# One conditioned transformer block on one core: two steps of the first 28 attention units change places

## The diff under test

In the units 1 to 27 the job of the unit moves from the end of the unit to the place between the two score pairs, where the product with V of the unit before stood, and that product moves to the end of the unit. Unit 0 stays as it was. Only TensorE's program changes; the order of the work on ScalarE, VectorE, GpSimd and the queue of SyncE is the same.

```diff
@@ early_unit(n) @@
     scores(n, 0)
     max_scores(maxima[0])
     if n == 0:
         job_evacuated(("MT", 0, 0))
         transposes(1, 0, ps_j)
     else:
-        attend(n - 1)
+        job(job_at(n))
     scores(n, 1)
     for mp in maxima[1:]:
         max_scores(mp)
-    job(job_at(n))
+    if n == 0:
+        job(job_at(n))
+    else:
+        attend(n - 1)
```

## What the kernel has to compute

```python
def _attention(x, W_q, W_k, W_v, W_o):
    q = split(x @ W_q.T)
    k = split(x @ W_k.T)
    v = split(x @ W_v.T)
    attn = softmax(scale * einsum('bnqd,bnkd->bnqk', q, k), axis=-1)
    o = einsum('bnqk,bnkd->bnqd', attn, v)
    o = o.transpose(0, 2, 1, 3).reshape(b, l, dm)
    return o @ W_o.T
x = x + a_alpha * _attention(_ada_rmsnorm(x, t, attn_gamma_w, attn_beta_w), W_q, W_k, W_v, W_o)
x = x + f_alpha * _swiglu(_ada_rmsnorm(x, t, ffn_gamma_w, ffn_beta_w), gate_w, hidden_w, out_w, out_b)
# then a layernorm over the last axis with a tanh-conditioned bias
```

## Where the time went without the edit

| what | value |
|---|---|
| time, median of 3 runs | 747.97 us |
| the profiled execution's own time | 749.84 us |
| its span | 748.0 us |
| TensorE matmul busy | 711.1 us (95%) |
| VectorE busy | 532.3 us (71%) |
| ScalarE busy | 467.4 us (62%) |
| GpSimd busy | 392.2 us (52%) |
| TensorE, one product with V of a unit (`attend`) | 1.06 us |
| TensorE, from the first matmul of a Q or K job to the next score pair | 1.6 us |

### One profiled run, no edit

The page is one execution under the profiler, slowest core; times in us unless marked ns, Lnnn a source line. Parts: engine busy times, 40 slices in busy tenths (PEclk is TensorE's granted clock), DMA queues, the critical chain, the costliest instruction groups (busy, mean ns, idle before and its releaser), DMA issues.

```text
span 748.0 us, 17410 instructions
## 1 busy us (share of the span) xinstructions
PE 711.1 (95%) x6660; PEld 498.2 (67%) x6660; DVE 532.3 (71%) x797; ACT 467.4 (62%) x860; POOL 392.2 (52%) x493
## 2 busy tenths in 40 slices
PE   6798999898999999999999999999999999999995
PEld 5443434566777667767777677776777667679895
DVE  4787787776577867777677877778677776336765
ACT  4467777775566766676667756676667655753431
POOL 4364242552367553876267553775267454872533
PEclk9789999999999999999999999999999999999998
DMA  7667657355353654265354655255353720332210
GB/s 229 172 226 238 208 162 281 112 165 182 116 162 117 205 166 157 61 207 157 122 171 123 213 150 171 60 172 164 109 181 104 207 82 3 89 95 65 56 46 29
DMA packets 63275, 107.17 MB, mean 143 GB/s; under 512 B 10480, under 2 KB 18344, under 8 KB 63192
## 3 DMA queue, kind: packets, MB, share of 16 engines
q1 hardware_dynamic: 61892, 104.66, 45.4%
q10 hardware_dynamic: 1172, 1.20, 0.6%
q0 software_dynamic: 128, 0.20, 0.1%
HBM read 57.50 MB, written 37.52 MB: 127 GB/s over the span
## 4 chain that ended last, share of the span: by engine, by line
PE 75%; DMA 7%; DVE 5%; ACT 4%; issue 3%; POOL 2%; SPq 2%; ACTq 0%; POOLq 0%; DVEq 0%
PE ps_x L1487 19%; PE ps_o L1463 13%; PE ps_o L1500 12%; PE ps_j L1358 11%; PE ps_s L1447 8%; PE ps_m L1428 6%; DVE mx L1175 2%; ACT prob L968 2%; PE ps_m L1487 2%; PE ps_s L1487 1%; DMA out_scratch<-o_raw 1%; DMA n_x<-n 1%; PE ps_j L1396 1%; DMA prob<-in_wk 1%; DMA ks<-stack_scratch 1%
## 5 line engine op out<-in xcount | busy, mean ns | idle before, releaser
L1175 DVE TENSOR_REDUCE mx<-ps_m 128x2 f32<-128x1024 f32 x211 | 256.9, 1217 | 61.9 <-PE ps_m L1428 61.6
L968 ACT ACTIVATE prob<-ps_s 128x1024 f32<-128x1024 f32 x219 | 223.5, 1021 | 44.8 <-PE ps_s L1447 43.9
L1463 PE MATMUL ps_o<-prob,v 128*32 128x512 f32 x1024 | 128.6, 603 | 0.1
L675 POOL TENSOR_TENSOR a_lo<-act_y,a_hi 128x256 fp32r<-128x256 f32 x100 | 73.7, 737 | 70.4 <-ACT a_hi L1001 69.5
L1447 PE MATMUL ps_s<-qs,ks 64*128 64x512 f32 x438 | 101.4, 458 | 4.8 <-issue 2.7
L1487 PE MATMUL ps_x<-n_x,gh_hi 64*128 64x256 f32 x872 | 96.7, 279 | 3.3 <-DMA n_x<-n 3.3
L1487 PE MATMUL ps_x<-n,gh_hi 64*128 64x256 f32 x872 | 98.6, 284 | 0.5 <-DVE act_y L1218 0.5
L1428 PE MATMUL ps_m<-ks,qs 64*128 64x512 f32 x422 | 89.2, 418 | 4.7 <-DVE mx L1175 2.2
L1447 PEld LDWEIGHTS ps_s<-qs,ks 64*128 64x128 f32 x438 | 41.6, 185 | 75.0 <-issue 54.1
L1216 DVE SCALAR_TENSOR_TENSOR act_y<-act_y,ps_x 128x256 f32<-128x256 f32 x109 | 45.6, 418 | 62.7 <-ACT act_y L994 62.4
L1487 PEld LDWEIGHTS ps_x<-n,gh_hi 64*128 64x128 f32 x872 | 75.0, 185 | 9.5 <-DVE act_y L1218 7.0
(11 more groups left out here) (182 smaller groups left out, 1493.8 us busy)
## 6 DMA issues: line engine op xcount, KB each, us to landing
qs<-stack_scratch SPq DMA_DIRECT2D x30, 512.0 KB, 4.5
ks<-stack_scratch SPq DMA_DIRECT2D x30, 512.0 KB, 6.4
stack_scratch<-qk_hi SPq DMA_DIRECT2D x56, 256.0 KB, 3.4
out_scratch<-o_raw SPq DMA_DIRECT2D x32, 256.0 KB, 2.3
n_x<-n SPq DMA_DIRECT2D x32, 256.0 KB, 3.7
stack_scratch<-qk_lo SPq DMA_DIRECT2D x28, 256.0 KB, 3.9
on_lo<-out_scratch SPq DMA_DIRECT2D x16, 256.0 KB
d_c<-reciprocal_scratch SPq DMA_DIRECT2D x16, 256.0 KB
```

The costliest lines, as they stand in the source:

```text
L675: pool.tensor_tensor(a_lo[:, e % RING, :], act_y[:, e % 2, :], a_hi[:, e % RING, :].bitcast(F32), ALU.subtract)\
L968: act.activation(prob[:, n % 3, 2 * h:2 * h + 2, :], score_pair(n, h)[:], ACT.Exp, scale=SCALE).then_inc(p_r, 1)
L1175: dve.tensor_reduce(mx[:, group % 2, :, h, qt], max_pair(mp)[:], AX.X, ALU.max).then_inc(mx_red, 1)
L1463: mm = pe.matmul(ps_o[32 * i:32 * i + 32, :], v[:, at:at + 32], prob[:, n % 3, i, :], start=(kb == 0), stop=(kb == TT - 1), skip_group_che ...
```

## Timing with the edit

The edit cost 1.1% of the run time.

The changed kernel took 755.2 us (median of 11 runs, 752.4 to 757.26), the kernel before beside it 747.49 us (11 runs, 745.07 to 751.8). The ratio is 1.0111, with a 95% interval of 1.0094 to 1.0128: slower by 1.1%. (Each ratio is the one on record; it differs by up to 0.2% from the quotient of the two medians.) A second measurement, taken later, gave 756.31 us beside 745.66 us, a ratio of 1.0150 (1.0127 to 1.0172).

The account below looks back on a forecast made before the run. TensorE was taken as the bound. Added waits of 4, 2 and about 2.7 us sum to 8.7 us; less about 1.5 us of replaced ring waits, 7 us remain, giving 755 us, range 749.5 to 760.

Parts of the forecast that it names:

- TensorE is the bound and little is to be won: In the stretch TensorE is busy 28.49 of 30 us; the change removes no work, at most 1.5 us per 30 us to win.
- Waits behind the readout of ps_o: ScalarE stands at ps_o every fourth unit until the V product ends; TensorE waits in units 5, 9, 13, 17, 21: 4 us.
- Waits between neighbouring jobs: Behind the last maxima block too little TensorE work covers VectorE's maximum and low part: 0.3 us, six times, 2 us.
- The norm in unit 25: Unit 25's transposes wait for the norm after unit 24's second exponential, with less work in between: about 2.7 us.
- About 1.5 us of old waits replaced: Some new TensorE waits take the place of ring waits already there, about 1.5 us, taken off the sum.
- The way to the other side, a freer ring of score banks and 744 us: Job readouts no longer hold up exponentials, the ring runs free, half the idle time (4 us) goes: 744 us.

## Review

### Why the prediction was right, and where its steps were not

The time, 755.2 us against a forecast of 755 us (749.5 to 760), came out as said, and so did the kind of loss: short waits of TensorE. That the two numbers agree so closely is luck. The forecast loss of 7 us stands against 7.7 us in the first measurement and 10.7 us in the second, where the kernel before was faster (745.7 us); several terms of the loss were left out, and in the traces a gain that was left out as well made up for part of them. The largest of the three chances (0.49) stood at a change within 1%; the measured 1.1% falls to the next (0.45).

**Main cause: TensorE waits where jobs now stand earlier than their suppliers and readers allow.** (A job is a projection or a set of transposes; all jobs write the one bank ps_j, so the next waits until the last has been read out.) TensorE's listed waits up to unit 28 rose from 7.0 to 17.0 us, and in two traces each that stretch from 99.4 and 100.1 us to 107.2 and 109.1 us, while the instructions compared kept their length. Runs isolate two sorts. With ScalarE and VectorE reading the job out earlier, between the two exponentials and between the maxima, and nothing else changed, the kernel took 750.0 us beside 745.9 us for before, a loss of 0.5% instead of 1.1 to 1.5%: the waits for readers. With the new order in units 22 to 27 alone it took 752.3 us, 6.5 us over before: there the waits for suppliers lie, 3.2 us for the norm and 2.1 us for the low part of the attention output. With only units 1 to 21 in the new order it took 749.3 us, 3.4 us over. No run takes the two waits for suppliers away, so their share is read from the trace.

**TensorE is the bound and little is to be won: held.** It was busy for 28.5 of 30 us in the middle of the stretch (100 to 130 us) and is now for 25.5.

**Waits behind the readout of ps_o (the sums of the products with V, which ScalarE reads in every fourth unit), forecast 4 us: the size held in the trace, the worth did not show.** The trace had 0.54 us in each of three units (forecast 0.65), 0.73 us (0.7) and 1.41 us (1.4), 3.8 us in sum. But with ps_o read one exponential later, which removed most of them, the kernel still took 754.5 us beside 745.9 us. The changed kernel itself was not timed beside that run, the two units that follow without a job still waited 0.65 us there each, and that trace had 23.9 us at half clock around the start instead of 10.2. What this term is worth in time stays open.

**Waits between neighbouring jobs, forecast 2 us: too small.** The first trace had 0.44 us in six places (forecast 0.3) and 0.61 us at the transposes of another unit, 3.3 us. The step missed a neighbour altogether: behind the late transposes of unit 25 the maxima's transpose waited 1.48 us for their readout. In the second trace, where half clock slowed TensorE there, this last wait is absent.

**The norm in unit 25, forecast 2.7 us: held.** The transposes waited 3.17 us for it instead of 0.38 us, 2.8 us more; the chain from unit 24's second exponential to the norm took the 5.1 us it took before.

**About 1.5 us of old waits replaced: held in size.** TensorE's waits for exponentials and maxima between 41 and 141 us were 5.2 us in sum in both kernels' first traces; the new sum holds 2.1 us behind the readout of ps_o, counted above, so 2.1 us of the old ones are gone. In the second traces it was 0.8 us.

**Missed: the attention output.** The projection of unit 23 also comes earlier, while the products with V that feed its chain end later. It waited 1.19 us for the output's low part, and 0.26 us more followed in unit 24.

**Missed: the clock.** From about the end of the wait of unit 25 the granted clock stood at half of full speed, that is at 1.2 instead of 2.4 GHz, for 3 to 7 us in four of the five traces in which the wait was left unfilled, and at full speed in the fifth. With 2.58 us of matmuls that nothing needs put into the wait, the one trace had no such stretch, and the kernel took 754.6 us beside 756.3 us: 1.7 us less. That these 1.7 us are the clock's is likely, not shown, since the half clock at the start also differed between the two traces (10.2 and 17.1 us). The Trainium skill, page "TensorE: Matmul & The Clock Gate", section "HAM oscillation — how this bites in real kernels", describes this for waits for DMA: they bring TensorE's clock to half, and the matmuls behind them pay half of the throttled time. The second trace agrees in kind, for a wait for GpSimd: 7 us at a mean clock of 0.53 followed the 3.18 us wait; in the first trace none followed the 3.17 us wait.

**Missed: what comes back later, in the traces.** The kernel before waited 3.28 us (in a second trace 3.07 us) for a DMA of swapped halves in unit 36, with 3.4 us at half clock behind it; the changed kernel waited 0.27 us there (0.28 us in its second trace). In the traces 3 to 4 us came back behind unit 28. The forecast stopped at unit 28 and took every wait to the end of the program.

**The way to the other side, a freer ring of score banks and 744 us, did not occur.** TensorE waited no less for exponentials and maxima: 5.2 us in sum before and after, in the second traces 3.8 and 5.1 us.

What stays open is how often the kernel before really has its wait in unit 36. The 20 untraced executions beside the later runs spanned 742.3 to 745.3 us, the two traced ones 748.0 and 747.5 us. The second traced one had a mean clock of 0.988. An estimate from its numbers: without its wait of 3.1 us and the 1.7 us that 3.4 us at half clock cost, it would span about 742.7 us at a mean clock of 0.990, and 15 of the 20 had 0.990 or more. So most of them probably had neither the wait nor the stretch, and then little or nothing came back in the 10.7 us of the second measurement. In the first the kernel before took 745.07 to 751.8 us, and some of its executions may have had both, which would make the 7.7 us the smaller number. The split into loss and give-back holds for the traces only. Why the swapped halves came late in the traces of before was not tried either; their copies landed there 3.9 to 5.0 us after the issue, and 3.2 to 3.7 us after it in the changed kernel.

### What to carry to other kernels

When a step is moved forward on one engine, list for each thing that moved both who supplies it and who reads it out, in the order in which those engines come to it: here the programs of ScalarE, VectorE and GpSimd kept the old order, and with the readers moved along the loss was 4.2 us instead of 7.7 to 10.7. Follow a lost microsecond past the end of the changed stretch, to the next long wait for a DMA, before counting it to the end. And look at the clock behind a wait of 3 us: it stood at half behind this one in four of five traces. In two traces it also fell behind waits of 0.7 and 0.5 us, so a stretch of half clock need not have a long wait ahead of it.

### What the runs showed of the hardware

- Work that nothing needs can shorten a program: with ten matmuls of 128x512 in a wait of TensorE, 2.58 us together, it took 754.6 instead of 756.3 us, at a mean clock of 0.985 to 0.992 instead of 0.979 to 0.985.
- One wait of 3.2 us of TensorE for GpSimd was followed by 3 to 7 us at half clock in four of five traces and by none in the fifth. In two traces 3.4 us at half clock followed waits of 0.7 and 0.5 us.
- Executions of the same program differ in the length of the half-clock stretch that ends around the first units: 17.1 and 10.2 us in the two traces of the kernel before. A single trace is no measure of a difference of a few us: the first traces of the two kernels differed by 2.6 us, the medians by 7.7 us.
- The same two programs differed by 1.11% in the first measurement and by 1.50% in the second, with intervals that just meet (up to 1.0128 and from 1.0127).
